# Weighing all gathered rows on ScalarE and spreading VectorE's four row sums over a tile

### Which function is being tuned?

```python
q = (x @ Wq).reshape(b, n, HEADS, DIM) * DIM ** (-0.5)
kv_scores, indices = _pk(x, Wq_pk, pk_keys)          # 16 weights and rows for each token and head
ind = indices + offsets[None, None, :, None]
k = jnp.einsum('bnhk,bnhkd->bnhd', kv_scores, keys_table[ind])
v = jnp.einsum('bnhk,bnhkd->bnhd', kv_scores, values_table[ind])
sim = jnp.einsum('bihd,bjhd->bhij', q, k)
...
attn = jax.nn.softmax(sim, axis=-1)
out = jnp.einsum('bhij,bjhd->bhid', attn, v)
return out.transpose(0, 2, 1, 3).reshape(b, n, HEADS * DIM) @ Wo
```

### What does the change do?

ScalarE weighs the rows of all four gathered heads: two copies a step from step 1 on, three a step in steps 29 to 31. VectorE's multiply of heads 2 and 3 (`sum_row`) is gone, and each head has a plain sum (`add_row`). The four sums are spread: head 0 behind the shift of the attention, head 1 between `weigh_rows` and `count_steps`, head 2 behind `split_rest`, head 3 at the start of the next tile. Slots of all heads are released by `summed`, and `slot_free` is gone.

```diff
         def add_row(dve, t, hd):
...
-            dve.wait_ge(weighed, 2 * t + hd + 1)
+            dve.wait_ge(weighed, GH * t + hd + 1)
             dve.tensor_reduce(kv[:, hd, :], got[:, hd].rearrange("p j c -> p c j"), AX.X, ALU.add).then_inc(summed, 1)
             dve.wait_ge(summed, GH + GH * t + hd + 1)
-
-        def sum_row(dve, t, hd, side):
-            if not isinstance(t, int) or t > 0:
-                dve.wait_ge(kv_turned, 2 * t)
-            dve.wait_ge(gathered[hd], 16 * TOP * (t + 1))
-            dve.tensor_tensor(prod, got[:, hd], grow(wts[:, side, hd, :], 2, 128), ALU.mult).then_inc(slot_free, 1)
-            dve.wait_ge(slot_free, 2 * t + hd + 1)
-            dve.tensor_reduce(kv[:, hd, :], prod.rearrange("p j c -> p c j"), AX.X, ALU.add).then_inc(summed, 1)
-            dve.wait_ge(summed, GH + GH * t + hd + 1)
...
         def vector_tile(dve, t, side, choose_next=True, attend=True):
             u = t + 2
+            if attend:
+                add_row(dve, t - 1, GH - 1)
             if choose_next:
                 link = rank_first(dve, u)
             split_rest(dve, t, 1)
...
                 attend_shift(dve, t - 1)
+            add_row(dve, t, 0)
             if choose_next:
                 link = place_rows(dve, u)
             if attend:
                 attend_scale(dve, t - 1)
             if choose_next:
                 weigh_rows(dve, u, link, 1 - side)
+            add_row(dve, t, 1)
+            if choose_next:
                 for d in range(DENSE):
                     count_steps(dve, u, d)
-            add_row(dve, t, 0)
-            if choose_next:
                 split_rest(dve, t + 1, 0)
-            add_row(dve, t, 1)
+            add_row(dve, t, 2)
             if choose_next:
                 split_low(dve, t + 1, 0)
-            sum_row(dve, t, 2, side)
             if attend:
                 attend_add(dve, t - 1)
-            sum_row(dve, t, 3, side)
...
         def scalar_tile(act, t, side, ahead=True, choose_next=True, attend=True):
...
                 exp_scores(act, t, n)
-                if 6 <= n < 22:
-                    for j in range(2 * n - 12, 2 * n - 10):
-                        weigh_row(act, t, j // TOP, side, j % TOP)
+                if n >= 1:
+                    first = 2 * n - 2 + max(0, n - 29)
+                    for j in range(first, first + (3 if n >= 29 else 2)):
+                        if j < GH * TOP:
+                            weigh_row(act, t, j // TOP, side, j % TOP)
...
         def gather(pool, t, side):
             wait_for(m, pool, posted, t + 1)
             for hd in range(GH):
-                if hd < 2:
-                    wait_for(m, pool, summed, GH * t + hd + 1)
-                else:
-                    wait_for(m, pool, slot_free, 2 * t + hd - 1)
+                wait_for(m, pool, summed, GH * t + hd + 1)
...
                 vector_tile(dve, TILES - 1, 1, choose_next=False)
+                add_row(dve, TILES - 1, GH - 1)
                 attend_shift(dve, TILES - 1)
```

More of the change, by code:

```diff
@@ L1494, in memory_attention @@
         w_shifted, w_exped, posted = sem("w_shifted"), sem("w_exped"), sem("rows_posted")
-        slot_free, summed, weighed = sem("slot_free"), sem("summed"), sem("rows_weighed")
+        summed, weighed = sem("summed"), sem("rows_weighed")
         gathered = [sem(f"gathered{i}") for i in range(GH)]
@@ L2225, in _ @@
                 dve.wait_ge(cls_posted, 1)
-                dve.engine_nop().then_inc(summed, GH)
+                dve.engine_nop().then_inc(summed, GH - CH_HEADS)
                 rank_rest(dve, 1, rank_first(dve, 1))
@@ L2233, in _ @@
                 for i in range(CH_HEADS):
-                    dve.tensor_tensor(prod, got[:, GH - CH_HEADS + i], grow(wts_cls[:, i, :], 2, 128), ALU.mult).then_inc(slot_free, 1)
-                    dve.wait_ge(slot_free, i + 1)
+                    dve.tensor_tensor(prod, got[:, GH - CH_HEADS + i], grow(wts_cls[:, i, :], 2, 128), ALU.mult).then_inc(summed, 1)
+                    dve.wait_ge(summed, GH - CH_HEADS + i + 1)
                     dve.tensor_reduce(kv[:, i, :], prod.rearrange("p j c -> p c j"), AX.X, ALU.add).then_inc(cls_summed, 1)
```

### What does the profiler show before the change?

The page is one execution under the profiler, slowest core; times in us unless marked ns, Lnnn a source line. Parts: engine busy times, 40 slices in busy tenths (PEclk is TensorE's granted clock), DMA queues, the critical chain, the costliest instruction groups (busy, mean ns, idle before and its releaser), DMA issues. The chain is left out here.

```text
span 3026.9 us, 64975 instructions
## 1 busy us (share of the span) xinstructions
PE 2657.7 (88%) x23019; PEld 2051.2 (68%) x23275; DVE 1763.7 (58%) x5013; ACT 1393.6 (46%) x2757; POOL 1167.2 (39%) x1069
## 2 busy tenths in 40 slices
PE   5999999999999999756726999989999899999997
PEld 3666676667666754532315888888888888888887
DVE  1243334323432343456677888877788787877853
ACT  0133223322432243123314766667666667766665
POOL 2010001000100000000037677777777777777774
PEclk9999979997999799657857999999999999999998
DMA  2100010001000000000051122112222112211211
GB/s 81 57 7 0 0 56 9 0 0 48 17 0 0 1 0 0 5 2 1 6 167 51 45 51 50 50 50 51 50 52 50 50 49 50 51 51 50 51 50 38
DMA packets 45618, 105.94 MB, mean 35 GB/s; under 512 B 22963, under 2 KB 23283, under 8 KB 44595
## 3 DMA queue, kind: packets, MB, share of 16 engines
q0 software_dynamic: 33792, 69.27, 9.1%
q1 hardware_dynamic: 11510, 32.37, 3.1%
HBM read 101.04 MB, written 0.53 MB: 34 GB/s over the span
## 5 line engine op out<-in xcount | busy, mean ns | idle before, releaser
L2062 POOL DMA_INDIRECT me_got<-in_table,me_rows x1024 | 1081.0, 1056 | 320.8 <-issue 311.5
L1745 PE MATMUL me_bank<-me_tab,me_wt 128*128 128x128 f32 x4096 | 583.1, 286 | 38.0 <-ACT me_wt L1757 34.5
L1745 PEld LDWEIGHTS me_bank<-me_tab,me_wt 128*128 128x128 f32 x4096 | 506.8, 195 | 78.4 <-issue 57.3
L1731 PE MATMUL me_bank<-me_split,me_spread 128*128 128x128 bf16 x6144 | 434.6, 221 | 52.6 <-issue 39.8
L1731 PEld LDWEIGHTS me_bank<-me_split,me_spread 128*128 128x128 bf16 x6144 | 393.4, 99 | 68.7 <-issue 3.4
L1757 ACT ACTIVATE me_wt<-me_bank 128x512 f32<-128x512 f32 x512 | 305.4, 597 | 285.6 <-remote 158.7
L1751 ACT ACTIVATE me_penalty<-me_bank,me_threshold 128x512 bf16<-128x512 f32 x512 | 348.4, 681 | 81.0 <-PE me_bank L1721 78.6
L759 DVE TENSOR_SCALAR relu<-bank 128x512 f32<-128x512 f32 x128 | 88.5, 691 | 406.1 <-PE bank L536 406.1
L357 POOL TENSOR_SCALAR mixw<-mixw,const 128x4608 f32<-128x4608 f32 x4 | 47.7, 11926 | 718.8 <-DMA mixw<-in_mixw 718.8
L536 PE MATMUL bank<-zt,const 96*128 96x512 f32 x512 | 261.9, 603 | 10.9 <-DVE mixed L719 7.1
L556 PEld LDWEIGHTS bank<-const,relu 128*128 128x128 f32 x1536 | 201.0, 191 | 92.4 <-issue 92.4
(11 more groups left out here) (318 smaller groups left out, 4027.1 us busy)
## 6 DMA issues: line engine op xcount, KB each, us to landing
mixw<-in_mixw SPq DMA_DIRECT2D x4, 4608.0 KB, 13.8
me_got<-in_table,me_rows POOLq DMA_INDIRECT x1024
me_got<-in_spread SPq DMA_DIRECT2D x1, 2048.0 KB, 7.5
const<-in_const SPq DMA_DIRECT2D x1, 658.5 KB
xin<-in_xin SPq DMA_DIRECT2D x1, 536.0 KB
me_got<-in_table,me_rows_cls POOLq DMA_INDIRECT x32, 2.6
out_h<-h SPq DMA_DIRECT2D x1, 512.0 KB, 4.4
tok_const<-in_tok_const SPq DMA_DIRECT2D x1, 194.0 KB, 2.3
```

What stands on the lines that cost most here:

```text
L1731: pe.matmul(bank[DS[n % 2]][:, 128 * i:128 * i + 128], spread[:, 4 * (n % BATCHES) + i, :], split[k][:, tokens(n)], start=(i == 0 and k == ...
L1745: ins = pe.matmul(o, wt[:, n % 2, 128 * i:128 * i + 128], tab[:, d, 4 * b + i, :], start=(b == 0 and i == 0), stop=(b == BATCHES - 1 and i ...
L2062: pool.indirect_dma_start(got[:, hd, j, :], None, io["table"], bass.IndirectOffsetOnAxis(rows[:, side, hd, j:j + 1], 0)).then_inc(gathered ...
```

### How fast was the old version?

| | before |
|---|---|
| median of 3 runs | 3020.22 us (3017.53 to 3026.47) |
| the profiled execution | 3028.84 us, its span 3026.9 us |
| PE (TensorE matmul) busy | 2657.7 us, 88% of the span |
| DVE (VectorE) busy | 1763.7 us, 58% |
| ACT (ScalarE) busy | 1393.6 us, 46% |
| POOL (GpSimd) busy | 1167.2 us, 39% |
| gathers (L2062, GpSimd), x1024 | 1081.0 us busy, mean 1056 ns; idle before them 320.8 us, of which 311.5 us "issue" |
| weighing on ScalarE (L1653), x512 | 174.9 us busy |
| chain that ended last | GpSimd's gathers 33% of the span, "issue" 11%, VectorE 4%, TensorE 1% |

### Faster or slower?

The edit cost 0.58% of the run time.

The changed kernel takes 3038.92 us (median of 5, 3034.24 to 3047.17); the kernel before takes 3022.55 us beside it (median of 5). The ratio is 1.0058, with a 95% interval from 1.0036 to 1.008: slower by 0.6%. The profiled execution after has a span of 3037.1 us, against 3026.9 us.

A forecast was written before the change was run, and what follows sets the result against it. GpSimd (87.0 us a tile) and TensorE (about 85.8) were taken as nearly level bounds. +2.4 - 1.7 = +0.7 us a tile, about +10 us over fourteen tiles, a few for filling, two gained at the end: 3031 us, range 2994 to 3050.

The forecast's parts named there:

- two effects of the change: Memory attention, each tile: TensorE stops about 2.4 us for late counts, and 1.7 us of gather wait falls away.
- The wait at the dense turn: Step 25 of each tile: TensorE should stop about 2.4 us for VectorE's first two counts.
- 7.4 us added: VectorE, each tile: two reduces of 3.70 us moved ahead of the counting of steps.
- 1.53 absorbed by a wait: VectorE's wait of 1.53 us before the softmax sum absorbs part of the added work; 5.9 us remain.
- 3.6 of slack: Step 25 before the change: first two counts done at 2279.1 us, TensorE arrives at 2282.7 us.
- the strongest way to the other side: Counts still in time as VectorE starts tiles earlier; only the 1.7 us gather wait falls away: 2996 us; no separate chance given.
- The gathers: GpSimd without VectorE's two multiplies: from 87.0 to some 84 us a tile, holding nobody any more: -1.7 us.
- a few for filling: First tile: the fourth head is wanted at step 25 already, which adds a few microseconds.
- -2 at the end: End of the kernel: gains two us, as the last sum needs no multiply.
- The tile's term: Each of fourteen tiles: +2.4 - 1.7 = +0.7 us, about +10 us in all.

### Why was the prediction right?

**Cause.** The prediction said that two effects of the change nearly cancel, with the loss a little the larger, and so it came. The kernel became 0.6% slower (3022.55 to 3038.92 us, ratio 1.0058, 1.0036 to 1.008) because two sums of 3.7 us were put ahead of VectorE's counts, which TensorE needs at step 25 of its 32. TensorE waited 19.7 us for them in eight tiles, 2.5 us each, where it had not waited before. With only one of the two sums, head 1's, put back behind the second count the wait was gone and the kernel took 3015.48 us. With the counts and splits ahead of the sums of heads 1 and 2, and nothing else altered, it took 2986.18 us: in eight tiles no wait of TensorE for another engine was left. The order of VectorE alone is thus worth some 53 us by the medians, and 46 us in the profiled executions from the first step on. ScalarE's added copies are not the cause: with 480 of the 512 left out the kernel took 3037.3 us, with the same wait.

**The wait at the dense turn.** The prediction counted 7.4 us added, 1.53 absorbed by a wait and 3.6 of slack. That leaves 2.3 us, which it gave as about 2.4. The trace shows 2.42 us in one tile, and 2.5 us on average. This step held to two tenths of a microsecond, because VectorE's chain hangs on signals of the steps 10 and 13 of the same tile, so its distance to step 25 is fixed. It also answers the strongest way to the other side, that VectorE would be earlier since it begins its tile earlier. The head start ends in these waits: from 2000 to 2700 us VectorE waited 11.2 us each time for the middle part of the split (66.9 us in six waits), against 5.9 us before (46.9 us in eight).

**The gathers.** The prediction held that each removed multiply frees GpSimd, from 87.0 to some 84 us a tile (two times 1.98 us by its own row, which is 83.1), and that TensorE then no longer waits for rows. Both came, larger: 82.6 us a tile, and 2.4 us a tile won back in steps 6 to 8 instead of 1.7. The wait itself was 1.8 us a tile over tiles 2 to 12, from nothing to 3.6 us in each. The other 0.6 us is TensorE's clock: behind the four longest of these waits, 2.3 to 3.6 us, the granted clock of steps 6 to 8 was 0.85 to 0.86 on average, and steps 7 and 8 took 5.9 to 6.2 us together instead of 4.6. The price of the multiplies was measured on the kernel with the counts first: with two multiplies of 128x2048 a tile added to it, whose results nobody reads, it went from 2986.18 to 3024.24 us. Beside a multiply of 2.29 us a gather takes up to 2.90 us instead of 0.94; beside a reduce of 3.70 us, which reads one operand, the gathers stay at 0.94. The multiplies are not alone in it: in the kernel after, gathers beside a comparison of two operands (L1604, 1.22 us) still take 1.68 us, and so the mean there is 987 ns and not 944. The Trainium skill ("SBUF — State Buffer", "SBUF: two separate sides") says that VectorE and GpSimd share a pair of ports, and that a VectorE operation with two inputs in SBUF holds it for the whole instruction against a GpSimd operation that reads SBUF. The rows agree: the gather, whose row numbers lie in SBUF, ends 0.8 us after the multiply does.

**The sum.** Forecast was +0.7 us in each of fourteen tiles, a few for filling and -2 at the end, 3031 us. Measured by tile: +1.45 us on average over tiles 2 to 12, +5.4 in tile 0, and -12 from the last tile on; the median rose by 16.4 us. The tile's term was mis-sized by half. To +2.5 (the wait) and -2.4 (the gathers) come +0.7 at step 25 beyond the wait, +0.4 at step 0 and +0.3 at step 31. Of the 0.7, about 0.5 is the clock's: behind four of the eleven waits it was at 1.2 GHz, its lower level (the rows stand in the last section). The 0.4 at step 0 goes with the clock too. Before, in four of the eleven tiles the granted clock was 1.00 in the 2.6 us from the first exponential of the tile on, behind TensorE's gap at the loop's end, and step 0 took 2.65 or 2.66 us; in the other seven it was 0.50 to 0.66 and step 0 took 4.2 to 5.2 us. After, it was 0.50 to 0.57 in all eleven, with 3.8 to 5.2 us. Why it held four times before is not shown, and the 0.3 at step 31 stays open. ScalarE's added copies are behind neither: with 480 of them left out the two steps took 4.14 and 5.60 us, against 4.20 and 5.60. The filling came as forecast: in tile 0 ScalarE waited 2.7 us at step 25 for the fourth head's first rows, and with the counts first, where the loss at the dense turn is gone, that tile was still 5.1 us longer than before. The last tile's gain was underrated: before, its step 6 took 8.70 us, as the gathers ran behind; after, 2.45 us. So part of the closeness is luck: over tiles 1 to 14 the forecast was 9.5 us too low, and at the end 10 us too high.

**What was overlooked.** The prediction counted waits alone, and not what the clock does behind them. It also weighed the early sums only as delays. With heads 0 and 1 summed as late as before and ScalarE weighing all heads, the kernel took 3113.16 us: GpSimd waited 69.8 us in seven waits for head 0's sum, as that releases the slot whose new rows ScalarE wants in step 1. So head 0's early sum is needed; head 1's ahead of the counts is not.

### What carries over to other kernels?

When work is moved between the instructions of an engine that is half idle, follow each signal that this engine gives to the busiest one: count the work ahead of it, subtract only the waits that lie between the signal and the last wait on the busy engine, and compare with the slack at the one place where it is needed. A gain of one part of a change (here 2.4 us a tile from unburdened gathers) can be hidden whole behind a loss of another part (2.5 us and more from the order) and be had once the two are told apart. A buffer's release is such a signal too: what is consumed earlier must also be released earlier.

### What did the runs show of the hardware beyond that?

TensorE's clock fell behind some of the new waits and not behind others of the same length. Stretches of 4 us of the kernel after, each at or behind one of these waits (the columns are the span, the busy time of the engines, then the granted clock):

```profile
1941.00:1945.00 4.00, 4.00 (x45) 3.71 (x46) 3.56 (x4) 2.69 (x7) 3.09 (x4) 1.00 0.17 43
2207.00:2211.00 4.00, 3.62 (x42) 3.49 (x43) 3.41 (x5) 2.49 (x7) 3.19 (x3) 1.00 0.20 51
2384.00:2388.00 4.00, 3.59 (x24) 3.31 (x25) 3.41 (x4) 0.99 (x4) 3.22 (x3) 0.57 0.23 55
2478.00:2482.00 4.00, 4.00 (x43) 3.53 (x43) 3.41 (x5) 2.46 (x6) 3.24 (x3) 0.79 0.20 49
```

TensorE's first matmul behind the waits of the first and the third one, then its timeline behind the wait ahead of the fourth:

```profile
1940.99 0.30 PE L1668 MATMUL me_bank<-tok_const,me_below 128*128 128x128 f32 x1 [2.51 <-DVE me_steps L1647]
...
2384.41 0.45 PE L1668 MATMUL me_bank<-tok_const,me_below 128*128 128x128 f32 x1 [2.41 <-DVE me_steps L1647]
...
2475.65 0.30 PE L1668 MATMUL me_bank<-tok_const,me_below 128*128 128x128 f32 x1 [2.51 <-DVE me_steps L1647]
...
2476.40 2.02 PE L1735 MATMUL me_bank<-me_tab,me_wt 128*128 128x128 f32 x8
...
2480.04 1.11 PE L1735 MATMUL me_bank<-me_tab,me_wt 128*128 128x128 f32 x8
```

Behind the wait of 2.41 us that ends at 2384.41 the clock was at 1.2 GHz (0.50 from 2385 to 2387 us); behind the wait of 2.51 us that ends at 1940.99 it stayed at 2.4 GHz (1.00). At the lower level the same eight matmuls took 2.02 us instead of 1.11. Over tiles 2 to 12 the clock fell behind four waits, of 2.41, 2.51, 2.51 and 2.54 us, and held behind seven, of 2.40 to 2.51 us. So the length of the wait does not decide it here, and what does is not shown. Step 25 took 6.6 to 7.0 us in those four tiles and 5.3 to 5.4 in the others, which is 0.5 us a tile on average. The Trainium skill ("TensorE: Matmul & The Clock Gate", "What's actually happening") says that a gate sets this clock by how busy the engine has been recently, with 1.2 and 2.4 GHz as its two states. The rows agree as to the two levels: whole microseconds show 0.50 or 1.00, and the mean of 0.79 belongs to a stretch that holds both.
